# Score masks of a two-block decoder kernel built in 32-row strips instead of whole-array products

## The chip, the cores and the metric

The kernel runs on one core of one Trainium2 chip. The metric is the device time of one execution in microseconds (us), taken as the median of several runs; lower is better. Engine names follow the profile: PE is the matrix engine (PEld its weight loads), DVE the vector engine, ACT the scalar engine, POOL the GpSimd engine, SP the engine that issues most DMAs.

## What is computed

Two blocks follow one another for 32 batch elements of 128 tokens and width 256. Block 0 is cross attention with 16 heads of 64; block 1 is a decoder layer: causal self attention, cross attention (16 heads of 16 each), and an MLP of width 1024. Cut to the lines that matter here:

```
attn = einsum("bhtd,bhsd->bhts", q, k) * scale          # self attention of block 1
attn = where(causal, -inf, attn)                        # triu(ones(T, T), 1)
attn = where(tgt_mask[:, None, None, :], -inf, attn)    # key padding mask, one row per batch element
x = x + einsum("bhts,bhsd->bhtd", softmax(attn), v) @ proj_w + proj_b
...
attn = where(enc_mask[:, None, None, :], -inf, attn)    # cross attention of block 1: key mask only
x = x + einsum("bhts,bhsd->bhtd", softmax(attn), v) @ out_w + out_b
x = x + gelu(layernorm(x) @ mlp1_w + mlp1_b) @ mlp2_w + mlp2_b
```

## The kernel before

The 32 batch elements are taken in 16 pairs. A *turn* works on two pairs at once: block 1 of pair i (stream B) and block 0 of pair i+1 (stream A), interleaved, so that one stream's products fill the other's waits. There is a first turn with stream A alone, a loop of 15 turns with both, and a last turn with stream B alone. Each engine has its own written-out list of steps per turn (the functions `turn`, one per engine), and the engines meet through counting semaphores. The order of the work is therefore fixed by hand in five lists.

All eight PSUM banks are shared out by the table `USES`: one line for each use of a bank in a turn, in the order of PE's list, with the semaphore that says when the bank is free again. `free(name, n, mode)` looks up the use before in the same bank and lets PE wait for its release. So a line of the table is also a wait.

A unit u of block 1's attention is one batch element of one of its two attentions: u = 0, 1 are the self attention of the pair's two elements, u = 2, 3 their cross attention. For each u the steps are:

- `scores(i, u)`: four banks `s`, one for each strip s of 32 rows (two heads of 16 features, split in two products by `p`). First a mask product fills each bank, then 16 products of query and key strips are added. The strips s = 0 to 3 use PE's rows 0 to 31, 32 to 63 and so on.
- DVE's `row_max` takes the maxima of the four banks, PE's `turn_max` turns them, DVE's `put_max` writes them into the query tile.
- `scores_turned(i, u)`: the scores again, with keys on partitions (banks `sT`), for u = 0, 1 with a causal mask product first; ACT's `exps` takes the exponential of each bank.
- `sums` and `weigh` (PE), `recips` and `scale_out` (DVE), `outT_high` (ACT), `outT_low` (DVE), and `attended` (PE) make the output, `residual` (DVE) adds it.

The mask product of `scores` is an identity matrix of 128 x 128 (`identb`, bf16) times the 128 x 128 mask of the batch element, repeated for four heads: 128 x 512, four times for each u. DVE's `masks` makes that mask once a turn: for the self attention the key mask and the causal mask in one tile, and two more small steps (`masked`, `poison`) which `residual` adds. `scores_turned` uses `identb` times `causalT` in the same way.

Block 0's steps carry a 0 in their names: `keys0`, `values0`, `queries0`, `scores0`, `row_max0`, `exps0`, `sums0`, `normalise_probs0`, `turn_probs0`, `keep_turned0`, `weigh0`, `attended0`. Ahead of the first turn POOL builds the constants (`consts_built`) and then issues the parameter DMAs; PE turns those parameters, and ACT and DVE split the weights.

Of the kernel before, what the change touches and what calls it, by code (L numbers as in the profile page):

```python
# [12 lines left out]
BF16 = mybir.dt.bfloat16  # L13
# [5 lines left out]
P = 128  # L19
PAIR = 2  # L20
EPS = 1e-5
MASKED = -3.0e38

MASKED_TURNED = -1.5e38
# [9 lines left out]
    masks_loaded=96, masks=5, ln_stats=12, ln_aggr=6, ln_var=6, rstd=6, xhat=6, xb=6, xT=6, hT=4, h3_hi=2, h3_lo=2,  # L34
# [9 lines left out]
def decoder_kernel(nc, a, out):  # L44
# [15 lines left out]
    with ctx:  # L60
        def sb(name, shape, dt=F32, stack=ctx):
# [6 lines left out]
                   "params_turned", "raw_loaded", "folded", "rows_spread", "rows_folded", "folds_done")})  # L68
# [31 lines left out]
        identb = sb("identb", [P, P], BF16)  # L100
        causal = sb("causal", [P, P], BF16)
        causalT = sb("causalT", [P, P], BF16)
# [45 lines left out]

        masked = sb("masked", [P, 2, PAIR])
        poison = sb("poison", [P, 2, PAIR])  # L150
# [21 lines left out]
        with ExitStack() as stack:  # L172
            stage = sb("stage", [P, 4, 2 * INNER], stack=stack)
            spread_rows = sb("spread_rows", [P, 2, T1, P], stack=stack)
        with ExitStack() as stack:
# [24 lines left out]
            outT = sb("outT", [P, D], stack=stack)  # L200
# [4 lines left out]
        with ExitStack() as stack:  # L205
            sb("below", [P, 13312], stack=stack)
# [15 lines left out]
        use("k2", 0, 4, "k2_done", 1, "B")  # L222
        use("v2", 0, 3, "v2_done", 1, "B")
        use("cT", 0, 0, "c_lo", 2, "A")
        use("xT", 0, 7, "hT", 1, "B")
        use("xT", 1, 4, "hT", 2, "B")
        use("qk", 0, 2, "k1_done", 1, "B")
        use("v1", 0, 4, "v1_done", 1, "B")
        use("qk", 1, 5, "k1_done", 2, "B")
        use("k0", 0, 0, "k0_done", 1, "A")  # L230
        use("s", 0, 7, "nmax", 1, "B")
        use("s", 1, 3, "nmax", 2, "B")
        use("s", 2, 1, "nmax", 3, "B")
        use("s", 3, 2, "nmax", 4, "B")
        use("v0", 0, 6, "v0_done", 1, "A")
        use("k0", 1, 0, "k0_done", 2, "A")
        use("mT", 0, 4, "aug", 1, "B")
        use("x0T", 0, 6, "x0_lo", 1, "A")
        use("sT", 0, 1, "ex", 1, "B")
        use("sT", 1, 4, "ex", 2, "B")  # L240
        use("sT", 2, 7, "ex", 3, "B")
        use("sT", 3, 2, "ex", 4, "B")
        use("s", 4, 6, "nmax", 5, "B")
        use("s", 5, 0, "nmax", 6, "B")
        use("s", 6, 5, "nmax", 7, "B")
        use("s", 7, 3, "nmax", 8, "B")
        use("q0", 0, 4, "q0_done", 1, "A")
        use("sm", 0, 2, "iv", 1, "B")
        use("q0", 1, 7, "q0_done", 2, "A")
        use("mT", 1, 0, "aug", 2, "B")  # L250
        use("pv", 0, 6, "mu", 1, "B")
        use("s0", 0, 2, "exp0", 1, "A")
        use("s0", 1, 4, "exp0", 2, "A")
        use("sT", 4, 0, "ex", 5, "B")
        use("sT", 5, 5, "ex", 6, "B")
        use("sT", 6, 3, "ex", 7, "B")
        use("sT", 7, 7, "ex", 8, "B")
        use("pr", 0, 6, "res", 1, "B")
        use("v1", 1, 0, "v1_done", 2, "B")
        use("s0", 2, 6, "exp0", 3, "A")  # L260
        use("s0", 3, 1, "exp0", 4, "A")
        use("sm", 1, 5, "iv", 2, "B")
        use("xT", 2, 7, "hT", 3, "B")
        use("pv", 1, 0, "mu", 2, "B")
        use("q2", 0, 2, "q_full", 3, "B")
        use("q0", 2, 5, "q0_done", 3, "A")
        use("pr", 1, 4, "res", 2, "B")
        use("k0", 2, 0, "k0_done", 3, "A")
        use("s", 8, 2, "nmax", 9, "B")
# [1444 lines left out]
```

## Time and profile before

| | |
|---|---|
| runs | 1523.38, 1524.73, 1527.31 us; median 1524.73 |
| the profiled execution | 1526.72 us, of which the trace spans 1525.0 |
| busy in the span | PE 1418.9 us (93%), DVE 1031.2 (68%), ACT 781.3 (51%), POOL 383.5 (25%) |
| granted TensorE clock | 0.989 in the mean |
| two of the 15 turns of the loop | 87.68 us and 88.41 us |

The span is counted from the first to the last instruction; 1.7 us lie outside it. A matmul's row gives its start and its duration, and neighbours overlap: what a block of them takes is the distance from its start to the start of the next block. A 4-byte product of plain f32 stands as two records in the trace, so the 16 strip products of one u are 32 records.

### The profile page before, as it was taken

To read this page: it belongs to the slowest core of one execution; us is meant where nothing else is said; L and a number is where in the kernel's file an instruction comes from. 1 tells how busy PE (TensorE), PEld (TensorE's weight loads), DVE (VectorE), ACT (ScalarE), POOL (GpSimd) and SP (SyncE) were. 2 spreads that over 40 slices of the span, in tenths; PEclk is the share of its full clock that TensorE was granted. 3 is DMA by queue.
4 is the path that set the end of the run, shared out by engine and by line. 5 is a ranking of instruction groups with operands and counts; after the bars stand their busy time and mean duration, and the time that the engine had idled before them with its cause. 6 is when DMAs were issued, how large, how long until landed. Compare 5 with 4: busy or idle time off the path is not lost.

```text
span 1525.0 us, 45658 instructions
## 1 busy us (share of the span) xinstructions
PE 1418.9 (93%) x17339; PEld 1210.7 (79%) x17339; DVE 1031.2 (68%) x2389; ACT 781.3 (51%) x1882; POOL 383.5 (25%) x564
## 2 busy tenths in 40 slices
PE   1689999999999999999999999999999999999966
PEld 1667888978888797878888787888888888888845
DVE  3336867677686767677676767768676776858654
ACT  3054646556464644646464555636455464646422
POOL 3012231322323232232223113222312322232300
PEclk9899999999999999999999999999999999999998
DMA  8100000000000000000000000000000000000000
GB/s 221 30 15 17 2 16 10 9 17 2 24 2 23 4 9 17 2 25 2 23 3 9 17 5 21 2 24 2 9 18 9 17 2 24 2 10 2 9 2 8
DMA packets 41704, 25.26 MB, mean 17 GB/s; under 512 B 24221, under 2 KB 40129, under 8 KB 41537
## 3 DMA queue, kind: packets, MB, share of 16 engines
q1 hardware_dynamic: 40928, 22.04, 5.4%
q8 instruction: 159, 2.61, 0.7%
q0 software_dynamic: 608, 0.54, 0.2%
q14 instruction: 9, 0.07, 0.0%
HBM read 18.38 MB, written 4.19 MB: 15 GB/s over the span
## 4 chain that ended last, share of the span: by engine, by line
issue 63%; POOL 20%; PE 11%; DVE 2%; DMA 1%; ACT 1%; POOLq 1%; SPq 0%; DVEq 0%; ACTq 0%
POOL probs L489 7%; PE bank L1244 3%; POOL rstd_t L495 3%; POOL xres L507 3%; POOL k L514 2%; POOL k L522 1%; POOL xres L485 1%; PE bank L1662 1%; POOL rstd_t L477 1%; PE bank L1466 1%; PE bank L1264 1%; PE bank L1384 1%; DMA brow<-in_L_xattn_mlp_b_dram 1%; PE bank L1426 1%; DMA wq<-in_L_xattn_q_w_dram 1%
## 5 line engine op out<-in xcount | busy, mean ns | idle before, releaser
L489 POOL TENSOR_TENSOR probs<-probs,rec 128x512 f32<-128x512 f32 x128 | 133.1, 1040 | 370.3 <-DVE rec L868 369.1
L495 POOL TENSOR_TENSOR rstd_t<-vare,minus_half 128x1 f32<-128x1 f32 x96 | 54.1, 564 | 663.9 <-DVE vare L832 663.9
L939 DVE TENSOR_REDUCE nmax_t<-bank 128x4 f32<-128x512 f32 x256 | 161.8, 685 | 87.3 <-PE bank L1426 85.1
L676 ACT ACTIVATE pts<-bank,key_add 128x512 f32<-128x512 f32 x256 | 154.9, 688 | 73.6 <-PE bank L1456 73.6
L619 ACT ACTIVATE probs<-bank,nmax_t 128x128 f32<-128x128 f32 x512 | 146.4, 383 | 16.1 <-DVE nmax_t L861 16.1
L954 DVE RECIPROCAL recT<-bank 128x256 f32<-128x256 f32 x64 | 112.5, 1757 | 30.9 <-PE bank L1466 29.7
L627 ACT ACTIVATE pts_t<-bank 128x512 f32<-128x512 f32 x128 | 76.8, 600 | 61.5 <-PE bank L1333 60.1
L861 DVE TENSOR_REDUCE nmax_t<-bank 128x4 f32<-128x512 f32 x128 | 86.2, 685 | 21.1 <-PE bank L1324 21.1
L866 DVE TENSOR_REDUCE sum<-probs 128x4 f32<-128x512 f32 x128 | 86.8, 678 | 19.6 <-ACT probs L619 19.6
L593 ACT ACTIVATE k<-bank 128x512 f32<-128x512 f32 x64 | 38.2, 597 | 103.9 <-PE bank L1264 103.4
L987 DVE CAST g_hi<-g_f 128x512 fp32r<-128x512 f32 x64 | 32.9, 514 | 79.1 <-PE bank L1244 53.6
L1426 PEld LDWEIGHTS bank<-k,q 32*128 32x128 f32 x2048 | 62.9, 186 | 27.1 <-issue 27.1
L1344 PE MATMUL bank<-pts_t,v 128*64 128x128 f32 x1024 | 84.2, 285 | 0.0
L634 ACT ACTIVATE oT_hi<-bank 128x256 fp32r<-128x256 f32 x128 | 47.3, 382 | 71.1 <-PE bank L1244 55.6
L1324 PE MATMUL bank<-k,q 64*128 64x128 f32 x1024 | 74.1, 284 | 10.3 <-DVE nmax_t L939 7.1
L1333 PE MATMUL bank<-ident,probs 128*128 128x128 f32 x512 | 80.1, 279 | 1.1 <-POOL probs L489 1.1
L1324 PEld LDWEIGHTS bank<-k,q 64*128 64x128 f32 x1024 | 62.1, 187 | 23.5 <-DVE nmax_t L939 9.9
L601 ACT ACTIVATE q<-bank,fold 128x256 f32<-128x256 f32 x128 | 54.2, 483 | 51.4 <-PE bank L1244 51.4
L1244 PE MATMUL bank<-x_hi,wq_hi 128*128 128x256 f32 x256 | 79.1, 309 | 1.4 <-DVE x_lo L847 1.4
L1244 PE MATMUL bank<-wo_hi,oT_hi 128*128 128x256 f32 x256 | 78.0, 305 | 0.9 <-DVE oT_lo L873 0.9
L1466 PE MATMUL bank<-pts,ones 128*32 128x128 f32 x2048 | 71.2, 278 | 8.1 <-DVE nmax_t L939 3.4
L1456 PEld LDWEIGHTS bank<-q,k 32*128 32x128 f32 x2048 | 63.6, 188 | 17.5 <-issue 17.5
(205 smaller groups left out, 4265.3 us busy)
## 6 DMA issues: line engine op xcount, KB each, us to landing
x_in<-in_x_dram SPq DMA_DIRECT2D x16, 256.0 KB, 3.5
out_dram<-xres SPq DMA_DIRECT2D x32, 128.0 KB, 1.7
c_in<-in_ctx_dram SPq DMA_DIRECT2D x16, 192.0 KB, 3.1
stage<-in_L_xattn_mlp_w_dram SPq DMA_DIRECT2D x2, 1024.0 KB, 6.5
c_in<-in_ctx_dram SPq DMA_DIRECT2D x16, 64.0 KB, 3.2
stage<-in_L_xattn_Wq_dram SPq DMA_DIRECT2D x1, 1024.0 KB, 15.5
stage<-in_L_xattn_Wo_dram SPq DMA_DIRECT2D x8, 128.0 KB, 13.3
m_in<-in_mask_BxS_bf_dram SPq DMA_DIRECT2D x64, 16.0 KB, 6.2
```

What stands on the lines that cost most here:

```text
L489: nc.gpsimd.tensor_tensor(probs0[:, g % 3], probs0[:, g % 3], rec0[:, g % 4, :].unsqueeze(2).to_broadcast([P, 4, T]), ALU.mult) \
L495: nc.gpsimd.tensor_tensor(rstd_t[:, b:b + 1], vare[:, b:b + 1], minus_half[:, b:b + 1], ALU.pow) \
L619: e = nc.scalar.activation(probs0[:, g % 3, h, :], heads("s0", g)[:, h, :], ACT.Exp, bias=nmax0_t[:, g % 4, h:h + 1])
L676: nc.scalar.activation(pts[:, s].rearrange("p h q -> p (h q)"), bank("sT", 4 * u + s)[:], ACT.Exp, bias=key_add[:, u // 2, u % 2:u % 2 + 1 ...
L861: nc.vector.tensor_reduce(nmax0_t[:, g % 4, :], heads("s0", g), AX, ALU.max, negate=True) \
L866: nc.vector.tensor_reduce(sum0_t[:, g % 4, :], probs0[:, g % 3], AX, ALU.add).then_inc(S["sum0"], 1)
L939: nc.vector.tensor_reduce(nmax_t[:, :, s, :, 0], bank("s", 4 * u + s)[:].rearrange("p (t r k) -> p t r k", t=T1, r=2), AX, ALU.max, negate ...
L954: nc.vector.reciprocal(recT[:], bank("sm", u)[:, 0:D]).then_inc(S["iv"], 1)
L1244: m = nc.tensor.matmul(dst, lhs[k][l], rhs[k][r], start=(first and k == 0 and p == 0), stop=(last and k == n - 1 and p == 2))
L1324: m = nc.tensor.matmul(heads("s0", g)[:, c, :], q0[r, c, tok], k0[r, c, tok], start=True, stop=True)
L1344: m = nc.tensor.matmul(bank("pv0", g)[HD0 * l:HD0 * l + HD0, k * T:(k + 1) * T], v0[:, g // 2 % 2, 2 * c + g % 2, :], pts0_t[:, g % 2, c, ...
L1466: m = nc.tensor.matmul(dst[STRIP * s:STRIP * s + STRIP, t * T:(t + 1) * T], values(8 * t + 2 * s + p), pts[:, s, 2 * t + p, :], start=(p = ...
```

## The change

The mask products now run in strips as well.

- **Key mask.** The mask rows of a batch element are the same on all partitions. `scores` takes 32 of them per strip: for strip s, the stationary operand is `lead[r]` (32 x 128, ones in the strip's first row and zeros elsewhere), the moving one `mask_add[r]` (32 x 512). Four products, one for each row group and bank.
- **Causal mask.** `causal_blocks` adds it to four banks in blocks of 32 columns: for each of the four column blocks c and each strip s one product of 32 x 128 (`pick[r, turned, c]`) with 32 x (4 x 32) (`tri[r, turned]`). That is 16 products for `scores` at u = 0, 1, behind the key mask, and 16 for `scores_turned` at u = 0, 1, in place of the four with `causalT`.
- **DVE.** `masks` becomes two steps instead of five, `residual` a plain addition. `scale_out` writes into `recT` itself (the tile `outT` is gone), and `recips` of u waits for `outT_low` of u-1.
- **Constants.** POOL builds `tri_f` and `edge` instead of `causal` and `causalT`, ahead of its parameter DMAs; DVE makes `pick`, `lead` and `tri` from them.
- **Order.** All five lists and the table of banks are written anew.

```diff
-                pe.wait_ge(S["masks"], at("masks", i, 3))
+                pe.wait_ge(S["masks"], at("masks", i, 2))
                 keys = k2 if att else k1
                 for s in range(4):
-                    nc.tensor.matmul(heads("s", 4 * u + s), identb[:], mask_add[:, att, b:b + 1, :].to_broadcast([P, 4, T]),
+                    r = slice(32 * s, 32 * s + 32)
+                    nc.tensor.matmul(heads("s", 4 * u + s), lead[r], mask_add[r, att, b:b + 1, :].to_broadcast([32, 4, T]),
                                      start=True, stop=False)
+                if att == 0:
+                    causal_blocks("s", u, 0)
...
+            def causal_blocks(name, u, turned):
+
+                for c in range(4):
+                    for s in range(4):
+                        r = slice(32 * s, 32 * s + 32)
+                        nc.tensor.matmul(heads(name, 4 * u + s)[:, :, 32 * c:32 * c + 32], pick[r, turned, c],
+                                         tri[r, turned:turned + 1].to_broadcast([32, 4, 32]),
+                                         start=(turned == 1 and c == 0), stop=False)
...
                 if att == 0:
-                    for s in range(4):
-                        nc.tensor.matmul(heads("sT", 4 * u + s), identb[:], causalT[:, None, :].to_broadcast([P, 4, T]),
-                                         start=True, stop=False)
+                    causal_blocks("sT", u, 1)
...
             def masks(i):
                 dve.wait_ge(S["masks_loaded"], at("masks_loaded", i, 96))
-                nc.vector.scalar_tensor_tensor(out=mask_add[:, 0], in0=m_in[:, 0], scalar=MASKED,
-                                               in1=causal[:, None, :].to_broadcast([P, PAIR, T]), op0=ALU.mult,
-                                               op1=ALU.min).then_inc(S["masks"], 1)
-                nc.vector.tensor_scalar(mask_add[:, 1], m_in[:, 1], MASKED, None, ALU.mult) \
-                    .then_inc(S["masks"], 1)
+                nc.vector.tensor_scalar(mask_add[:], m_in[:], MASKED, None, ALU.mult).then_inc(S["masks"], 1)
                 nc.vector.tensor_scalar(key_add[:], km_in[:], MASKED_TURNED, None, ALU.mult).then_inc(S["masks"], 1)
-                dve.wait_ge(S["masks"], at("masks", i, 3))
-                nc.vector.tensor_reduce(masked[:], mask_add[:], AX, ALU.max).then_inc(S["masks"], 1)
-                dve.wait_ge(S["masks"], at("masks", i, 4))
-                nc.vector.tensor_scalar(poison[:], masked[:], 4.0, 0.0, ALU.mult, ALU.mult).then_inc(S["masks"], 1)
...
+        use("s", 4, 5, "nmax", 5, "B")
...
+        use("sT", 0, 5, "ex", 1, "B")
...
+        use("sT", 8, 3, "ex", 9, "B")
...
+        use("s", 15, 3, "nmax", 16, "B")
...
-            pool.wait_ge(S["consts_built"], 15)
+            pool.wait_ge(S["consts_built"], 13)
+            nc.gpsimd.affine_select(out=tri_f[:, 1], in_=tri_f[:, 1], compare_op=ALU.is_ge, fill=MASKED_TURNED, base=0,
+                                    pattern=[[32, 4], [1, 32]], channel_multiplier=-1).then_inc(S["consts_built"], 1)
+
+            pool.wait_ge(S["consts_built"], 14)
+            nc.gpsimd.affine_select(out=tri_f[:, 0], in_=tri_f[:, 0], compare_op=ALU.is_ge, fill=0.0, base=0,
+                                    pattern=[[-32, 4], [0, 32]], channel_multiplier=1).then_inc(S["consts_built"], 1)
...
+            for r in range(0, P, 32):
+                pool.wait_ge(S["consts_built"], 17 + r // 32)
+                nc.gpsimd.affine_select(out=edge[:], in_=edge[:], compare_op=ALU.not_equal, fill=1.0,
+                                        base=-r - 31, pattern=[[31, 2]], channel_multiplier=1) \
+                    .then_inc(S["consts_built"], 1)
+            pool.wait_ge(S["consts_built"], 21)
             for name, (c0, n, ap) in COL.items():
                 pool.dma_start(prow[c0:c0 + n, :], ap.rearrange("(t p) -> t p", p=P)).then_inc(S["params_loaded"], 16)
```

Three places of PE's list show what moved. The first is the loop's stretch from `turn_max(0)` to `scores_turned(0)` and `scores(1)`. Before (rows with REGISTER_ALU or ISA are waits and address steps; L1435 is `turn_max`, L1281 `turn_x0`, L1449 and L1456 `scores_turned`, L1420 and L1426 `scores`):

```order
L1435 MATMUL bank<-ident,nmax_t 128x128 x2
L1281 MATMUL bank<-ident,x_in 128x128 x4
L1236 REGISTER_ALU x2
L1449 MATMUL bank<-causalT,identb 128x512 x4
L1456 MATMUL bank<-q,k 128x128 x16
L1236 REGISTER_ALU x3
L1412 REGISTER_ALU
L1420 MATMUL bank<-mask_add,identb 128x512 x4
L1426 MATMUL bank<-k,q 128x128 x16
```

And now (L1481 `turn_max`, L1464, L1445 and L1472 `scores`, L1315 `turn_x0`, L1445 and L1500 `scores_turned`):

```order
L1481 MATMUL bank<-ident,nmax_t 128x128 x2
L1270 REGISTER_ALU x3
L1455 REGISTER_ALU
L1464 MATMUL bank<-mask_add,lead 128x512 x4
L1445 MATMUL bank<-tri,pick 128x4x32 x16
L1472 MATMUL bank<-k,q 128x128 x16
L1315 MATMUL bank<-ident,x_in 128x128 x4
L1270 REGISTER_ALU x2
L1445 MATMUL bank<-tri,pick 128x4x32 x16
L1500 MATMUL bank<-q,k 128x128 x16
```

`scores(1)` now stands ahead of `turn_x0` and `scores_turned(0)`; only the four transposes of `turn_x0` separate it from `scores_turned(0)`.

The second place is the stretch from `scores_turned(1)` to `sums(1)`. Before (six rows of L1244 are `attended(0)`, L1402 `values1(1)`, L1324 `scores0(1)`, L1466 `sums(1)`):

```order
L1456 MATMUL bank<-q,k 128x128 x16
L1244 MATMUL bank<-mid_hi,o1T_hi 128x256
L1244 MATMUL bank<-mid_lo,o1T_hi 128x256
L1244 MATMUL bank<-mid_hi,o1T_lo 128x256
L1244 MATMUL bank<-mid_hi,o1T_hi 128x256
L1244 MATMUL bank<-mid_lo,o1T_hi 128x256
L1244 MATMUL bank<-mid_hi,o1T_lo 128x256
L1402 MATMUL bank<-wv,h_f 128x256 x2
L1324 MATMUL bank<-k,q 128x128 x8
L1466 MATMUL bank<-pts,ones 32x128 x16
```

And now (L1500 `scores_turned(1)`, L1278 `attended(0)`, L1358 `scores0(1)`, L1510 `sums(1)`):

```order
L1500 MATMUL bank<-q,k 128x128 x16
L1278 MATMUL bank<-mid_hi,o1T_hi 128x256
L1278 MATMUL bank<-mid_lo,o1T_hi 128x256
L1278 MATMUL bank<-mid_hi,o1T_lo 128x256
L1278 MATMUL bank<-mid_hi,o1T_hi 128x256
L1278 MATMUL bank<-mid_lo,o1T_hi 128x256
L1278 MATMUL bank<-mid_hi,o1T_lo 128x256
L1358 MATMUL bank<-k,q 128x128 x8
L1510 MATMUL bank<-pts,ones 32x128 x16
```

`values1(1)` has left this stretch; it stands ahead of `turn_max(0)` now.

The third place is `turn_max(2)` and what follows. Before (L1420 and L1426 are `scores(3)`, L1456 is `scores_turned(2)`):

```order
L1435 MATMUL bank<-ident,nmax_t 128x128 x2
L1236 REGISTER_ALU
L1412 REGISTER_ALU
L1420 MATMUL bank<-mask_add,identb 128x512 x4
L1426 MATMUL bank<-k,q 128x128 x16
L1236 REGISTER_ALU
L1456 MATMUL bank<-q,k 128x128 x16
```

And now (L1367 is `turn_probs0(1)`, L1500 `scores_turned(2)`, L1464 and L1472 `scores(3)`):

```order
L1481 MATMUL bank<-ident,nmax_t 128x128 x2
L1270 REGISTER_ALU
L1367 MATMUL bank<-ident,probs 128x128 x4
L1500 MATMUL bank<-q,k 128x128 x16
L1270 REGISTER_ALU x2
L1455 REGISTER_ALU
L1464 MATMUL bank<-mask_add,lead 128x512 x4
L1472 MATMUL bank<-k,q 128x128 x16
```

`scores_turned(2)` and `scores(3)` have changed places, and only `turn_probs0(1)` stands between `turn_max(2)` and `scores_turned(2)`.

## Rows read from the trace of the kernel before

**Rows 1.** Two whole turns by window: length, then busy PE, PEld, DVE, ACT, POOL, clock.

```profile
213.36:301.04 87.68, 86.03 (x1078) 73.58 (x1078) 63.02 (x147) 47.81 (x118) 23.20 (x34) 1.00 0.05 12
741.15:829.56 88.41, 86.23 (x1078) 73.52 (x1078) 62.99 (x147) 47.83 (x118) 23.27 (x34) 1.00 0.05 12
```

**Rows 2.** PE's waits over seven turns (213.36 to 829.56): total, times, longest.

```profile
PE bank L1281 <- ACT v L610: 5.1, 7, 0.7
PE bank L1377 <- DVE h_f L906: 3.6, 8, 0.5
PE bank L1324 <- DVE nmax_t L939: 3.3, 7, 0.5
PE bank L1466 <- issue: 1.6, 3, 0.7
```

**Rows 3.** PE in order of time, units 0, 2 and 3: start, duration, line, tiles, count.

```profile
748.03 1.17 PE L1426 MATMUL bank<-k,q 32*128 32x128 f32 x32
749.13 0.50 PE L1271 MATMUL bank<-wv_hi,cT_hi 128*128 128x512 f32 x1
...
782.93 0.38 PE L1435 MATMUL bank<-ident,nmax_t 128*128 128x128 f32 x2
783.14 1.03 PE L1420 MATMUL bank<-mask_add,identb 128*128 128x512 bf16 x4
784.10 1.17 PE L1426 MATMUL bank<-k,q 32*128 32x128 f32 x32
785.10 1.07 PE L1456 MATMUL bank<-q,k 32*128 32x128 f32 x32
```

**Rows 4.** PE in order of time: whole-array f32 products, and the fastest strips.

```profile
741.42 1.98 PE L1384 MATMUL bank<-h_f,wqk 128*128 128x128 f32 x16
743.24 1.03 PE L1402 MATMUL bank<-wv,h_f 128*128 128x256 f32 x4
...
709.22 1.08 PE L1466 MATMUL bank<-pts,ones 128*32 128x128 f32 x32
710.11 1.06 PE L1466 MATMUL bank<-pts,v 128*32 128x128 f32 x32
```

**Rows 5.** PE in order of time: four transposes, then a mask block.

```profile
752.93 0.66 PE L1281 MATMUL bank<-ident,x_in 128*128 128x128 f32 x4 [0.74 <-ACT v L610]
753.46 1.02 PE L1449 MATMUL bank<-causalT,identb 128*128 128x512 bf16 x4
```

**Rows 6.** PE in order of time: from attended(0) (its first row) to sums(1).

```profile
766.23 0.38 PE L1244 MATMUL bank<-mid_hi,o1T_hi 128*128 128x256 f32 x1
...
767.06 1.13 PE L1402 MATMUL bank<-wv,h_f 128*128 128x256 f32 x4
768.12 1.16 PE L1324 MATMUL bank<-k,q 64*128 64x128 f32 x16
769.22 0.64 PE L1466 MATMUL bank<-pts,ones 128*32 128x128 f32 x16
```

**Rows 7.** ACT and DVE in order of time: the steps that answer those products.

```profile
755.60 2.42 ACT L676 ACTIVATE pts<-bank,key_add 128x512 f32<-128x512 f32 x4 [1.38 <-PE bank L1456]
...
749.22 2.48 DVE L939 TENSOR_REDUCE nmax_t<-bank 128x4 f32<-128x512 f32 x4 [1.30 <-PE bank L1426]
...
783.35 0.88 DVE L946 SCALAR_TENSOR_TENSOR q<-bank,halves,q 128x256 f32<-128x256 f32 x2
```

**Rows 8.** PE in order of time, in the last turn: the mask block of unit 2.

```profile
1476.09 1.02 PE L1420 MATMUL bank<-mask_add,identb 128*128 128x512 bf16 x4 [0.84 <-DVE xres L973]
```

**Rows 9.** The start: POOL's constants and DMAs, and what waits for them.

```profile
2.16 0.28 POOL L454 TENSOR_SCALAR_AFFINE_SELECT causalT<-causalT 128x128 bf16<-128x128 bf16 x1
...
2.99 1.17 POOL L464 TENSOR_SCALAR_AFFINE_SELECT firsts<-firsts 128x2 f32<-128x2 f32 x4
4.53 0.75 POOL L469 DMA_DIRECT2D pts<-in_L_xattn_gamma_dram  x1 [0.37 <-POOL firsts L464]
...
22.39 0.29 PE L1654 MATMUL bank<-ident,pts 36*128 36x36 f32 x1 [22.39 <-DMA brow<-in_L_xattn_mlp_b_dram]
```

More of the change, by code:

```diff
@@ L1024, in turn @@
                     put_max(i, 0)
+                    keep_values1(i, 1)
+                    row_max(i, 1, 0)
                 if mode != LAST:
@@ L1068, in turn @@
                     row_max(i, 2, 3)
-                    split_queries(i, 3)
+                if mode != LAST:
+                    row_max0(j, 4)
+                if mode != PRE:
+                    put_max(i, 2)
                 if mode != LAST:
@@ L1354, in attended0 @@
                 if n == 0:
-                    nc.tensor.matmul(bank("w0")[:], identb[:], causal[:, 0:1].to_broadcast([P, 2 * D]), start=True, stop=False)
+                    nc.tensor.matmul(bank("w0")[:], lead[:], pick[:, 0, 0, P - 1:P].to_broadcast([P, 2 * D]), start=True, stop=False)
                 w = [(W["wo"][0][:, 4 * half + k, :], W["wo"][1][:, 4 * half + k, :]) for k in range(4)]
@@ L1536, in turn @@
                 if mode != PRE:
+                    values1(i, 1, mode)
                     turn_max(i, 0, mode)
+                    scores(i, 1, mode)
                 if mode != LAST:
@@ L1550, in turn @@
                     turn_max(i, 1, mode)
+                    sums(i, 0, mode)
                     weigh(i, 0, mode)
@@ L1567, in turn @@
                 if mode != PRE:
[L1568 removed]
+                    queries2(i, 0, mode)
                 if mode != LAST:
@@ L1571, in turn @@
                 if mode != PRE:
+                    attended(i, 1, mode)
+                if mode != LAST:
+                    queries0(j, 3, mode)
+                if mode != PRE:
                     scores(i, 2, mode)
-                    turn_x(i, 2, 1, mode)
                 if mode != LAST:
@@ L1576, in turn @@
                 if mode != PRE:
-                    queries2(i, 1, mode)
+                    turn_x(i, 2, 1, mode)
                 if mode != LAST:
                     turn_probs0(j, 0, mode)
-                    queries0(j, 3, mode)
+                    scores0(j, 2, mode)
                 if mode != PRE:
+                    queries2(i, 1, mode)
                     turn_max(i, 2, mode)
+                if mode != LAST:
+                    turn_probs0(j, 1, mode)
+                if mode != PRE:
+                    scores_turned(i, 2, mode)
                     scores(i, 3, mode)
-                    scores_turned(i, 2, mode)
-                if mode != LAST:
-                    scores0(j, 2, mode)
-                    turn_probs0(j, 1, mode)
-                    values0(j, 1, mode)
-                if mode != PRE:
-                    sums(i, 2, mode)
                 if mode != LAST:
@@ L1611, in turn @@
                 if mode != LAST:
+                    weigh0(j, 3, mode)
+                if mode != PRE:
+                    attended(i, 2, mode)
+                if mode != LAST:
                     attended0(j, 0, mode)
-                    weigh0(j, 3, mode)
-                    turn_probs0(j, 4, mode)
                     values0(j, 2, mode)
+                    turn_probs0(j, 5, mode)
+                    values0(j, 3, mode)
                 if mode != PRE:
```

488 lines of the change are left out of this document (244 added, 244 removed).

## The prediction

> **What bounds the kernel now.** I read the windows first, then PE's waits, then PE's rows in order of time. In the windows the reader is to see that a turn of 87.7 to 88.4 us holds 86.0 to 86.2 us of busy PE, at the full level of the granted clock, while DVE has 63 us, ACT 48 and POOL 23 [rows 1]. From 213.36 to 829.56 there are seven turns, so 88.03 us each. PE is the bound: whatever its list loses in the loop comes off the time, unless another engine's answer is late instead.
>
> The waits of PE say how near the others are. Each turn has 0.73 us before `turn_x0` (its bank is freed by `keep_values0`), 0.47 before `scores0(2)` (bank freed by `row_max`) and 0.45 before `turn_x`; in three turns of seven a stall of about 0.5 named "issue" comes on top [rows 2]. That is all the slack there is.
>
> **The mask blocks, old price.** A mask block of four products, 128 x 512 in bf16, takes 783.14 to 784.10, which is 0.96 us or 0.24 for each product [rows 3]. The turned one is of the same kind. A turn has six: four in `scores`, two in `scores_turned`, 5.76 us together.
>
> **New price of the key mask.** The same 512 columns go through four row groups at once. No row shows bf16 strips, so I bound them. Below: perfect overlap, 0.24. Above: no overlap, 0.96. The nearest row is the f32 strip block: 32 records in 1.10 us (748.03 to 749.13), eight rounds of four, 0.137 a round [rows 3]; one f32 record on the whole array takes 1.82/16 = 0.114 [rows 4]. Four side by side thus cost 1.21 times one. I take 0.24 x 1.21 = 0.29.
>
> **New price of the causal blocks.** Sixteen records of 128 columns, four rounds. By columns alone a round is a quarter of 0.24, so 0.24 for the block: the lower bound. Sixteen records at the pace of f32 row strips (1.10/32 = 0.034) give 0.55: the upper bound with overlap; without any, 16 x 0.06 = 0.96. The fastest records of this kernel come 0.89/32 = 0.028 us apart (709.22 to 710.11) [rows 4]. I take that pace, since nothing here shows PE issuing faster: 16 x 0.028 = 0.45.
>
> The Trainium skill, "TensorE: Matmul & The Clock Gate", section "Wait — 56ns, not 53.3ns?", speaks against this change: without hardware decoding each matmul costs the sequencer about 62 ns, however small it is. By that, an estimate from the page, sixteen records would be 0.99 us. The trace disagrees for f32 strips: 28 ns each.
>
> **Sum for PE.** Four key masks at 0.29 and four causal blocks (two in `scores`, two in `scores_turned`) at 0.45 are 2.96 against 5.76: 2.8 us less work a turn. With causal blocks at 0.24 it would be 3.6; at 0.55, and 0.34 for the key mask, 2.2.
>
> **The waits that the new order brings.** PE's list was rewritten, and four places leave too little between a product and the answer that PE needs. The measures are: an answer begins 1.19 us after a strip block begins (749.22 against 748.03); each of the four `row_max` or `exps` takes 0.6 to 0.65 (2.48 and 2.42 for four); release costs about 0.04 (783.35 against 782.93 + 0.38) [rows 3, 7].
>
> - `scores_turned(0)` now takes for its first bank the one that `scores(1)` filled (bank 5), so it waits for `row_max(1, 0)`, and only `turn_x0`, 0.53 us [rows 5], covers it: 1.19 + 0.65 + 0.04 - 1.10 - 0.53 = 0.25.
> - `sums(1)` needs all four `exps(1)`. `values1(1)` has left this stretch, so behind `scores_turned(1)` stand only `attended(0)`, 0.83, and `scores0(1)`, 1.10 [rows 6]: 1.19 + 2.42 + 0.04 - 1.10 - 0.83 - 1.10 = 0.62.
> - `scores_turned(2)` needs `put_max(2)`, which starts 0.42 after `turn_max` and lasts 0.88 [rows 3, 7]. Between them now stand `turn_max` itself, 0.21, and four transposes, 0.53: 0.42 + 0.88 + 0.04 - 0.74 = 0.60. Before, `scores(3)` covered it.
> - `scores(3)` now follows `scores_turned(2)` directly, and its last bank (3) is the first one of `scores_turned(2)`, freed by `exps(2, 0)`: 1.19 + 0.65 + 0.04 - 1.00 = 0.88.
>
> Behind `scores(3)` the same pattern recurs once more, weaker (`scores0(3)` on the bank of `exps(3, 0)`, with `weigh0(1)` between): 0.2, an estimate. Together 2.5 us. What waits behind them on PE is everything, as its list is in order. In return two old waits go: `turn_x0` no longer takes the bank of `keep_values0`, and `scores0(2)` stands later: 1.2 us [rows 2]. Net 1.3 us more waiting. I hold it between 0.6 (DVE and ACT answer earlier than in the rows) and 2.4 (further places of 0.2 to 0.3 that I found just covered, such as `attended(0)` and `scores_turned(3)`).
>
> So a turn loses 2.8 - 1.3 = 1.5 us, and 15 turns 22.5 us.
>
> **The other edits.** `masks` sheds three DVE steps, `residual` gets simpler, and `recips` waits for `outT_low` of the unit before; DVE is idle 25 us of a turn [rows 1] and `recips` comes after that step in its list anyway. I cost these at nothing: PE's own products are the cover. If PE waited for `masks`, their price would show before `scores(0)`, where no wait stands now. The last turn has no stream A; there the mask block of unit 2 follows a wait [rows 8], so it lies on the path, and that of unit 3 behind it: 2 x 0.67, I take 1.4 less (0 to 2.8). The start gets longer: POOL adds two selects of 0.28 and four chained ones (1.17, and a gap of 0.37) ahead of its parameter DMAs, less one memset. The last of these DMAs ends the wait of PE's first product at 22.39 [rows 9], and weight splitting stands behind it. I add 2.0 (0 to 2.5: the DMAs may land at the same time, if they were held by others).
>
> **The sum.** The profiled execution took 1526.7 us, 1525.0 of them in the span. 1526.7 - 22.5 - 1.4 + 2.0 = 1504.8. It stands 2.0 above the median of the runs, so the forecast for the median is 1502.8; I say 1503.
>
> **Rivals.**
>
> 1. *Strips at column pace.* If a causal block costs 0.24, a turn loses 3.6 - 1.3 = 2.3, 15 turns 34.5: 1491. With the net waiting at 0.6 as well, 3.0 a turn: 1480. For it: records can follow each other closely where row groups differ. Against: none here are under 0.028 apart. Chance 0.17.
> 2. *The waits eat it all.* PE's work falls by 2.8, but other engines' answers set the turn. At a net 2.8 more waiting the result is about 1525. For it: old waits were 1.7 us a turn, so the slack is thin, and every wait named above depends on PE being faster. Against: DVE and ACT are idle 25 and 40 us a turn. Chance 0.07.
> 3. *Slower: bf16 strips do not overlap.* If the strips' records run one after the other, key mask and causal block cost 0.96 each: 4 x 1.92 = 7.68 against 5.76, 1.9 more, with the waits 3.2 a turn: 1525 + 48 = 1573. It turns the sign once key mask and causal block together pass (5.76 - 1.3)/4 = 1.1 us; I have 0.74. For it: no row shows bf16 strips or their weight loads. Against: f32 strips overlap nearly fully [rows 3]. Chance 0.05.
> 4. *Slower: short records one after the other.* If the key masks overlap, but the sixteen short records of a causal block follow each other no faster than on the whole array, a quarter of 0.24 each, the block is 0.96 and 1.25 with the key mask: 5.0 against 5.76, 0.8 less work, 1.3 more waiting: 0.5 more a turn, 1533. For it: no row shows records under 0.028 apart, and these are the shortest of the kernel. Against: 32 longer ones take 0.89 [rows 4]. Chance 0.02. The rule of the Trainium skill above (same page and section) would make this case.
>
> **How the numbers follow.** The forecast has 0.69. Its own range, work 2.2 to 3.2 less and waiting 0.6 to 1.6 more in the likelier pairings, is 0.7 to 2.4 a turn: 1489 to 1515. For 8 in 10 I reach down over the first rival, to 1480, and up to 1517. A measurement of this kernel cannot tell less than 0.3%, 4.6 us, from no change. Faster by more: forecast and first rival, 0.86. Within: the second, 0.07. Slower: third and fourth, 0.07.
>
> **What would show it.** In the profile after, turns of about 86.5 us. PE rows: key mask to causal block 0.29 apart, causal block to strips 0.45; the same distances at 0.24, or at 0.96, mean the first or the third rival. Waits of PE before `sums(1)` (for `exps`), `scores_turned(2)` (for `put_max`) and `scores(3)` (for `exps`), 0.6 to 0.9 each, and none before `turn_x0`. The first parameter DMA at about 6.5 instead of 4.5. The forecast is wrong if the mask blocks cost as much as before, or if PE's waiting grows by more than 2.8 us a turn.

## The result, and the profile after

| | before | after |
|---|---|---|
| median of the runs | 1524.06 us (4 runs) | 1479.13 us (4 runs, 1477.31 to 1482.75) |
| profiled execution, span | 1526.72, 1525.0 us | 1479.84, 1478.1 us |
| mean turn of the loop, 14 turns | 87.9 us | 85.2 us |
| last turn, to PE's end | 80.0 us | 75.6 us |

The ratio is 0.9705, with an interval from 0.968 to 0.9729. The kernel became faster by 45 us; the forecast had said 22. (The turns are the distances of the first transposes of the context, from 123.8 to 1354.5 and from 121.9 to 1314.7; the last turn is what is left to PE's last product, less one more loop turn.)

Two turns of the changed kernel by window, in the columns of [rows 1]:

```profile
718.49:803.65 85.16, 81.56 (x1134) 72.91 (x1134) 63.33 (x145) 47.53 (x118) 22.97 (x33) 1.00 0.05 12
803.65:888.80 85.15, 81.56 (x1134) 72.91 (x1134) 63.32 (x144) 47.52 (x118) 22.96 (x33) 1.00 0.05 12
```

PE's busy time fell from 86.0 to 81.6 us, though it issues 56 more products a turn, and 3.6 us of a turn are idle now in place of 1.7 to 2.2 (in the mean of 14 turns 3.62 against 1.79). PE's waits over seven turns (207.1 to 803.7), which answer to [rows 2]; L1464 is the key mask, L1445 the causal block, L1500 the strips of `scores_turned`, L1358 `scores0`, L1411 `turn_x`, L1278 `attended`:

```profile
PE bank L1464 <- DVE q L939: 7.1, 7, 1.0
PE bank L1500 <- ACT pts_t L646: 4.4, 7, 0.6
PE bank L1445 <- DVE nmax_t L947: 3.3, 7, 0.5
PE bank L1358 <- issue: 3.2, 14, 0.3
PE bank L1411 <- DVE h_f L914: 2.9, 7, 0.4
PE bank L1500 <- issue: 2.0, 7, 0.3
PE bank L1278 <- DVE o1T_lo L973: 1.3, 7, 0.2
```

`turn_x0`'s wait is gone, and so are the stalls named "issue" inside `sums(1)`; `scores(3)` (L1464), `scores_turned(2)` (L1500) and `scores_turned(0)` (L1445) wait instead. The mask blocks in order of time, unit 0, and the three new waits:

```profile
725.85 0.39 PE L1464 MATMUL bank<-mask_add,lead 32*128 32x512 bf16 x4
726.08 0.39 PE L1445 MATMUL bank<-tri,pick 32*128 32x128 bf16 x16
726.30 1.11 PE L1472 MATMUL bank<-k,q 32*128 32x128 f32 x32
727.35 0.50 PE L1305 MATMUL bank<-wv_hi,cT_hi 128*128 128x512 f32 x1
...
733.60 0.40 PE L1445 MATMUL bank<-tri,pick 32*128 32x128 bf16 x16 [0.48 <-DVE nmax_t L947]
...
759.89 1.17 PE L1500 MATMUL bank<-q,k 32*128 32x128 f32 x32 [0.62 <-ACT pts_t L646]
762.08 0.40 PE L1464 MATMUL bank<-mask_add,lead 32*128 32x512 bf16 x4 [1.02 <-DVE q L939]
```

From start to start the key mask takes 0.23 us and the causal block 0.22, where a whole-array block took 0.96 [rows 3]. Eight blocks make 1.8 us a turn against 5.76 for six. A row here merges all the records of a block, and inside it they do not follow each other evenly. In the window from 726.07 to 726.09 four records of the causal block have started, in 726.07 to 726.13 still four, in 726.07 to 726.15 eight:

```profile
726.08 0.22 PE L1445 MATMUL bank<-tri,pick 32*128 32x128 bf16 x4
...
726.08 0.28 PE L1445 MATMUL bank<-tri,pick 32*128 32x128 bf16 x8
```

In the trace the single starts are 726.078, 726.080, 726.084 and 726.087, then 726.133: four records within 0.01 us, and the next round of four 0.056 us after the first. The 14 ns a record that the experiments speak of are the mean over such rounds.

### The profile page after: what moved, and what is told of

It reads as the page before. It is cut to its first block, busy times and chain, and to the rows that moved or that the text cites. A ratio compares the mean times of both kernels' runs of the same rounds, so it can differ in the third digit from the quotient of the medians.

```text
span 1478.1 us, 47408 instructions
## 1 busy us (share of the span) xinstructions
PE 1346.3 (91%) x18219; PEld 1201.1 (81%) x18235; DVE 1039.2 (70%) x2363; ACT 776.2 (53%) x1882; POOL 380.8 (26%) x570
## 4 chain that ended last, share of the span: by engine, by line
issue 65%; POOL 19%; PE 10%; DVE 3%; DMA 1%; ACT 1%; POOLq 1%; SPq 0%; DVEq 0%; ACTq 0%
POOL probs L510 7%; PE bank L1278 3%; POOL xres L528 3%; POOL rstd_t L516 3%; POOL xres L506 1%; POOL k L535 1%; POOL k L543 1%; POOL rstd_t L498 1%; PE bank L1700 1%; PE bank L1510 1%; DMA wq<-in_L_xattn_q_w_dram 1%; PE bank L1298 1%; PE bank L1358 1%; PE bank L1305 1%; PE bank L1418 1%
## 5 line engine op out<-in xcount | busy, mean ns | idle before, releaser
L638 ACT ACTIVATE probs<-bank,nmax_t 128x128 f32<-128x128 f32 x512 | 143.1, 392 | 5.5 <-DVE nmax_t L877 5.5
L954 DVE SCALAR_TENSOR_TENSOR q<-bank,halves,q 128x256 f32<-128x256 f32 x128 | 56.1, 480 | 64.4 <-PE bank L1481 64.4
L1500 PE MATMUL bank<-q,k 32*128 32x128 f32 x2048 | 74.4, 282 | 14.5 <-ACT pts_t L646 9.4
L1378 PE MATMUL bank<-pts_t,v 128*64 128x128 f32 x1024 | 84.7, 286 | 2.6 <-ACT probs L638 1.7
L1358 PE MATMUL bank<-k,q 64*128 64x128 f32 x1024 | 74.6, 284 | 10.0 <-issue 6.8
L1367 PE MATMUL bank<-ident,probs 128*128 128x128 f32 x512 | 81.9, 283 | 1.5 <-POOL probs L510 1.5
L1500 PEld LDWEIGHTS bank<-q,k 32*128 32x128 f32 x2048 | 64.6, 188 | 21.8 <-DVE q L954 13.9
L1358 PEld LDWEIGHTS bank<-k,q 64*128 64x128 f32 x1024 | 63.8, 188 | 22.4 <-issue 9.8
L889 DVE TENSOR_TENSOR oT_lo<-bank,oT_hi 128x256 fp32r<-128x256 f32 x128 | 52.1, 418 | 39.6 <-ACT oT_hi L653 36.4
L1278 PE MATMUL bank<-wo_hi,oT_hi 128*128 128x256 f32 x256 | 77.8, 304 | 1.7 <-DVE oT_lo L889 1.3
L669 ACT ACTIVATE qf<-bank,fold 128x128 f32<-128x128 f32 x128 | 39.9, 363 | 74.3 <-PE bank L1418 46.8
L1298 PE MATMUL bank<-cT_hi,wk_hi 128*128 128x256 f32 x256 | 74.3, 301 | 2.1 <-DVE cT_hi L870 1.8
L1278 PE MATMUL bank<-x_hi,wq_hi 128*128 128x256 f32 x256 | 74.9, 292 | 1.6 <-DVE x_lo L863 1.6
```

The source lines that it names most:

```text
L638: e = nc.scalar.activation(probs0[:, g % 3, h, :], heads("s0", g)[:, h, :], ACT.Exp, bias=nmax0_t[:, g % 4, h:h + 1])
L1278: m = nc.tensor.matmul(dst, lhs[k][l], rhs[k][r], start=(first and k == 0 and p == 0), stop=(last and k == n - 1 and p == 2))
L1298: m = nc.tensor.matmul(dst[:, t * TOK:(t + 1) * TOK], w, c, start=(k == 0), stop=(k == len(terms) - 1))
L1358: m = nc.tensor.matmul(heads("s0", g)[:, c, :], q0[r, c, tok], k0[r, c, tok], start=True, stop=True)
L1500: m = nc.tensor.matmul(heads("sT", 4 * u + s)[:, 2 * t + p, :], keys[r, p, t, tok], q1[r, b, p, t, :], start=(att == 1), stop=(att == 1 or ...
```

## The experiments

Theory P, after the result: the blocks cost what the rows show, 3.96 us less work a turn, and the new order gives back 1.3. Its main rival, O: the strips gain what I forecast and the new order gives the rest. Twelve kernels ran.

| kernel | median, us | ratio to before, interval |
|---|---|---|
| old_masks_new_order | 1584.31 | 1.0388 (1.0366 to 1.041) |
| strips_old_order | 1479.32 | 0.9703 (0.9674 to 0.9731) |
| causal_twice | 1537.41 | 1.0076 (1.0042 to 1.011) |
| strip_by_strip | 1478.25 | 0.9695 (0.9668 to 0.9722) |
| causal_twice_lone | 1498.16 | 0.9816 (0.9792 to 0.9841) |
| old_masks_new_order_lone | 1559.1 | 1.0211 (1.0185 to 1.0237) |
| after_lone | 1479.62 | 0.9704 (0.9678 to 0.9731) |
| halves_lone | 1487.46 | 0.9749 (0.9722 to 0.9777) |
| old_order_late_last | 1475.95 | 0.9679 (0.9659 to 0.9699) |
| old_order_values_first | 1528.51 | 1.0015 (0.9979 to 1.005) |
| old_order_few_rows | 1459.53 | 0.9574 (0.9553 to 0.9594) |
| after_late_last | 1471.39 | 0.9648 (0.9625 to 0.967) |

**Masks and order apart.** The change has two halves, the masks and the lists with their banks. Each was run with the old form of the other.

```diff
 # old_masks_new_order: the kernel before, with
-use(...) table and the four turn() lists of before
+use(...) table and the four turn() lists of the change
 # strips_old_order: the changed kernel, with the table and the lists of before
```

> The kernel before, its whole-array mask blocks kept, with the banks and the four engines' lists of the changed kernel. Theory P (price): the drop of 45 us comes from the mask blocks alone, 8 at 0.22 to 0.23 us a turn for 6 at 0.96, which is 3.96 us a turn, and the new order costs some 1.4 us of waiting a turn. Then this kernel is slower than the kernel before: 1524 + 15 x 1.4 = 1545 at most, 1525 at least if the longer blocks cover the new waits; mask blocks 0.96 each. Rival O (order): the strips gain what I forecast, 2.8 us a turn or less, and the new order gives the rest; then 1500 to 1515.

> The changed kernel with the banks and the four engines' lists of the kernel before: only the masks differ from before. Theory P: 3.96 us less PE work a turn, 15 turns: 1524 - 59 = 1465 if no wait grows, up to 1485 if the old waits (1.9 us a turn) grow by as much as 1.3. Key mask and causal block 0.22 to 0.24 apart. Rival O: the strips alone gain less than half of the 45 us: 1500 to 1510.

The strips in the old order reach 1479.32, the same as the change: the order gives nothing to the 45 us, and O falls. An undisturbed turn is 84.7 us there against 87.7 before: PE is busy 82.6 us of it against 86.0, and idle 2.1 against 1.7.

```profile
293.37:378.12 84.75, 82.62 (x1136) 72.94 (x1134) 61.73 (x144) 47.84 (x118) 23.07 (x33) 1.00 0.05 12
```

The new order with the old masks is 60 us slower than the kernel before, far outside both theories. One part of it was the first sign of something that I had not looked for: 13 of its turns have a stall of up to 1.7 us in the middle of the products of `sums(1)` (L1467 there), where nothing is waited for. Its waits name it (200 to 1430: total, times, longest):

```profile
PE bank L1467 <- issue: 14.6, 13, 1.7
```

**A causal block by itself.**

```diff
 if att == 0:
     causal_blocks("s", u, 0)
+    causal_blocks("s", u, 0, again=True)
```

> The changed kernel with every causal block issued twice: 4 blocks of 16 records more a turn, 64 records. The causal mask is added twice. Theory P: a block lies wholly on PE's path and costs what the rows show, 0.22 us: 4 x 0.22 x 15 = 13 us more, 1492. Rival H (the distance of the rows hides a part that PE pays elsewhere, as my forecast of 0.45 would have it): 27 us more, 1506. Rival A (absorbed by the waits behind the blocks, 3.3 us a turn): within 4 us of 1479.

58 us more, not 13, and more than any of the three said. The doubled blocks themselves cost what P says: 32 records in 0.44 (755.35 to 755.79 in that trace). The rest stands further on. PE of this kernel in order of time, from `scores0(1)`:

```profile
774.12 1.16 PE L1358 MATMUL bank<-k,q 64*128 64x128 f32 x16 [0.49 <-issue]
775.33 0.86 PE L1512 MATMUL bank<-pts,ones 128*32 128x128 f32 x22
778.50 0.52 PE L1512 MATMUL bank<-pts,ones 128*32 128x128 f32 x9 [2.32 <-issue]
```

After 22 of the 32 records of `sums(1)` PE stops for 2.32 us; `sums` has its waits ahead of the first record and none between. The DMA queues in two windows, 766 to 776 and 776 to 778.6 (queue, packets, MB, share):

```profile
q1 hardware_dynamic: 1294, 0.13, 9.0%
...
q8 instruction: 1, 0.02, 2.3%
q1 hardware_dynamic: 32, 0.00, 0.6%
```

For ten microseconds 1294 small packets run (0.13 MB) and not one instruction transfer. 1004 of the packets are the next turn's masks, 512 of 128 bytes and 492 of 1 byte; most others belong to the loads before them. When they end, an instruction transfer of 16 KB begins, and PE goes on. The kernel before had a weaker form of it: the stall "issue" of [rows 2] is of the same place.

```profile
770.37 0.65 PE L1466 MATMUL bank<-pts,ones 128*32 128x128 f32 x16 [0.51 <-issue]
```

So theory F: a turn's list of PE is brought in by 16 KB transfers as PE goes along, the one that is due about 20 us into a turn is held behind the mask loads, and whether PE runs dry depends on how far it has come when they end. Short records with a weight load each use up the list quickly. The Trainium skill, "Runtime: NRT & Kernel Launch", section "Instruction fetch mechanics", says that engines refill their instruction memory in 16 KiB blocks by DMA and that crossing into the next block is mostly hidden. The transfers agree in size; here one was not hidden. That the transfer is PE's own is inferred; no row names the engine that it serves. The times speak for it. Six of the traces (the kernel before, causal_twice, and four of the kernels with one half of the change) have 51 stalls of over 0.5 us named "issue" inside a block between 200 and 1430 us. In every one PE goes on 1.2 to 1.6 us after the end of an instruction transfer, and that transfer began in the last 2.5 us of the mask packets or as they ended. The other traces, the changed kernel's among them, have no such stall.

**One strip after another.**

```diff
-for c in range(4):
-    for s in range(4):
+for s in range(4):
+    for c in range(4):
```

> The changed kernel with the 16 records of a causal block in another order: the four of one strip after each other, then the next strip. Same records, same columns. Theory R (the pace of 14 ns comes from four row groups working side by side, so that neighbours in the list must be of different groups): a strip's four records take 4 x 0.053 = 0.21 us, and a block up to 0.85: 0.63 x 4 x 15 = 38 us more at most, 1500 to 1517. Rival I (PE starts such records every 14 ns whatever their group, or each group has its own queue): 1479, block 0.22 to 0.27.

My theory R falls: the time is the same, and so is the block, 0.22:

```profile
724.21 0.43 PE L1445 MATMUL bank<-tri,pick 32*128 32x128 bf16 x16
724.43 1.15 PE L1472 MATMUL bank<-k,q 32*128 32x128 f32 x32
```

Four records of one strip in a row do not hold up the next strip's. The single starts speak for a queue of each group's own, though no row names a record's group: they fall into four chains side by side, each with steps of 0.055 to 0.067 us. With the other list four start within 0.01 us, so a fixed pace of 14 ns, the first form of rival I, is excluded. The list need not alternate between the groups.

**The mask loads taken away.** In four kernels the loads of later turns bring the masks of one partition only, so nearly all small packets are gone and everything else stays.

```diff
-sp.dma_start(m_in[:, m, b, :], m_v[m][i, b:b + 1, :].to_broadcast([P, T]))
+sp.dma_start(m_in[0:1, m, b, :], m_v[m][i, b:b + 1, :].to_broadcast([1, T]))
...
-sp.dma_start(km_in[:, m, :], km_v[m][i], ...)
+sp.dma_start(km_in[0:1, m, :], km_v[m][i][0:1], ...)
```

> The kernel with every causal block twice (1537 us), but from the second turn on the masks are loaded for one partition only; the other partitions keep the masks of the first turn, so the later loads are left out. In the run with every causal block twice PE stopped in the middle of the products of sums(1), 2.3 us in most turns, where no semaphore is waited for, and an instruction transfer of 16 KB began at that moment, right after the small packets of the mask loads had ended. Theory F (PE's instruction transfer is held up by the mask loads): with the small packets gone the stall goes, and what is left is the price of 4 x 16 records, 0.22 us each: 1479 + 13 = 1492, within 5. Rival L (the stall belongs to the longer list of PE, or to the double blocks themselves): 1530 to 1540.

> The whole-array mask blocks in the changed kernel's order (1584 us), with the same one-partition loads; the masks of later turns are left out. There a turn was 91.9 us, with a stall of 1.4 us inside sums(1) and 0.4 before values1. Theory F: the stall inside sums(1) goes, 1.4 x 15 = 21 us: 1563, within 6. Rival W (PE waits there for the exps, and the products of the stall are only misplaced): 1580 to 1586.

> The changed kernel itself with the one-partition loads; the masks of later turns are left out. Theory F: the changed kernel's turns show no stall inside sums(1), its transfer comes just in time, so nothing changes: 1476 to 1480. Rival H (the mask loads also cost where nothing shows, in the short waits named issue, 0.7 us a turn): 1466 to 1470.

> The changed kernel with one-partition loads (the masks of later turns left out) and every causal block in 32 records of 64 columns (16 of a row by four heads) in place of 16 of 128: the same columns. Theory C (the block goes at the pace of columns, four row groups side by side): no change, 0.22 a block: 1476 to 1482. Rival N (a record has a least price: the 14 ns a record of the changed kernel are already the pace of issuing): 0.45 a block, 0.22 x 4 x 15 = 13 us more: 1492. What lies between gives the pace of short records: 32 records at 10 ns would be 0.32 a block, 1485.

The stall is gone in both kernels that had it: 1537 became 1498, 1584 became 1559 (1563 expected). The first is 6 us above F's number; its usual turn is 86.10 against 85.17, 0.93 more for 64 records, which is 14 us and P's price, and three turns are 1.6 longer. Those three are the turns of the loop in whose course the granted clock stood at 0.50, its lower level (166.34 to 169.75, 1115.24 to 1118.66 and 1289.32 to 1292.74); they make the other 5 us. The changed kernel does not move, as F said: its own transfer comes just in time. In 737.6 to 746.5 of its trace there are 1035 small packets and no instruction transfer; from 746.5 to 748 there is one, and PE, in the middle of `weigh(1)`, does not stop.

```profile
q1 hardware_dynamic: 1035, 0.06, 6.5%
...
q8 instruction: 1, 0.02, 4.0%
q1 hardware_dynamic: 32, 0.00, 1.0%
```

The halves show the pace: 32 records of 64 columns take 0.23, 7 ns each, and the strips behind them 0.07 more than behind 16 records (1.12 against 1.05).

```profile
726.51 0.39 PE L1465 MATMUL bank<-mask_add,lead 32*128 32x512 bf16 x4
726.74 0.41 PE L1446 MATMUL bank<-tri,pick 32*128 32x64 bf16 x32
726.97 1.19 PE L1473 MATMUL bank<-k,q 32*128 32x128 f32 x32
728.09 0.50 PE L1305 MATMUL bank<-wv_hi,cT_hi 128*128 128x512 f32 x1
```

An undisturbed turn is 0.24 us longer than that of after_lone (85.46 against 85.23), 4 us in 15 turns. One turn, of 87.00, is 1.5 longer still, with the granted clock at 0.50 from 1019.92 to 1023.33. The other 3 of the 8 us lie ahead of the loop and in the last turn, 1.4 and about 2 in the two profiled executions; why is open. Theory C holds for the block.

**Waits in another sequence, and a better kernel.** With the strips, the old order waits 0.71 at `turn_x0` and 0.60 at `scores(1)`. PE of strips_old_order, and DVE's step that frees the bank:

```profile
730.68 0.66 PE L1314 MATMUL bank<-ident,x_in 128*128 128x128 f32 x4 [0.71 <-ACT v L631]
...
733.22 0.40 PE L1463 MATMUL bank<-mask_add,lead 32*128 32x512 bf16 x4 [0.60 <-DVE x_lo L868]
...
732.01 0.69 DVE L868 TENSOR_TENSOR x_lo<-bank,x_hi 128x512 fp32r<-128x512 f32 x1 [1.12 <-ACT x_hi L600]
```

```diff
 # scores (late_last; the same idea in scores_turned)
-for s in range(4):
-    free("s", 4 * u + s, mode)
-pe.wait_ge(S["q_split"], ...)
 ... waits for the keys and the masks
+for s in LATE_S[u]:      # u = 1 of the old order: queries, banks 1, 2, 3, and 0 last
+    q_split or free("s", 4 * u + s, mode)
 # values_first: also, on ScalarE
 keep_keys0(j, 0)
+keep_values0(j, 0)
 keep_keys0(j, 1)
-keep_values0(j, 0)
 # few_rows: also, in the loads from the second turn on
-sp.dma_start(m_in[:, m, b, :], ...to_broadcast([P, T]))
+sp.dma_start(m_in[0:P:32, m, b, :], ...to_broadcast([4, T]))
```

> The new masks in the old order (1479 us), with PE's waits ahead of scores and scores_turned in another sequence: what has long been done is waited for first, what comes late last (in scores(1) the bank that x0_low frees, in scores_turned(0) the bank of turn_max). In that kernel's trace x0_low ends at 732.70 and scores(1) begins at 733.22, though an answer usually reaches PE in 0.04: theory W (each further wait that stands behind the late one in PE's list takes its own time, some 0.09 us, though it is met): 0.4 us less a turn, 1473. Rival S (the signal itself comes that late): 1479.

> The kernel with the late waits last, and on ScalarE keep_values0(0) ahead of the second keep_keys0 (PE makes the values first, and turn_x0 waited 0.71 us for their bank while ScalarE had been idle for 3.4 us). Theory W: turn_x0 begins 0.7 earlier, scores_turned(0) 0.3 earlier, as it then waits for put_max(0): 0.3 us a turn, 4.5 us less than the kernel with the late waits last, 1468. Rival B (the wait comes back whole further on): 1473.

> The same, and from the second turn on the key masks are loaded into the four partitions that the strips read (0, 32, 64, 96) in place of 128; the rows of the others meet zeros. Theory F: 496 fewer small packets a turn ahead of PE's instruction transfer, so the turns of 85.4 us (about one in four, 0.7 longer, stall inside sums(1)) become like the others: 2 to 3 us less, 1465. Rival K (the 512 one-byte packets of the transposed key mask that remain hold the transfer up alone): no change, 1468.

> The changed kernel with the same edit of PE's waits alone (in scores_turned(0) the bank that row_max(1, 0) frees is waited for last, in scores(3) the last bank and the queries). Theory W: 0.2 us less before scores_turned(0) and 0.1 before scores(3), 0.3 x 15 = 5 us: 1474. Rival S: 1479.

The late wait last: in the old order x_lo now ends at 732.79 and `scores(1)` follows 0.15 later, not 0.52.

```profile
732.94 0.40 PE L1467 MATMUL bank<-mask_add,lead 32*128 32x512 bf16 x4 [0.22 <-DVE x_lo L870]
732.10 0.69 DVE L870 TENSOR_TENSOR x_lo<-bank,x_hi 128x512 fp32r<-128x512 f32 x1 [1.11 <-ACT x_hi L602]
```

Six waits, met already, stood behind the late one. PE's sequencer takes them in four steps, 0.09 us from each to the next: the late wait is taken at 732.74, and the steps behind it (lines 1269, 1454 and 1459) at 732.84, 732.93, 733.02 and 733.12. Together they are the 0.37 that went. W's mechanism holds, with its 0.09 a step. Its sum is clear in the changed order only, 1471.39 (turns of 84.83 against 85.17); in the old order undisturbed turns went from 84.7 to 84.4, but more of them have the stall, and the 3 us are within the two intervals.

The values first: 1528.51 where I expected 1468. PE did get to `turn_x0` earlier, and so ran dry earlier, in `scores_turned(1)`. Its waits in 14 turns (200 to 1430), and one turn in order of time:

```profile
PE bank L1503 <- issue: 45.8, 14, 4.4
...
760.87 0.88 PE L1503 MATMUL bank<-q,k 32*128 32x128 f32 x19
766.15 1.23 PE L1503 MATMUL bank<-q,k 32*128 32x128 f32 x13 [4.40 <-issue]
```

The DMA queues of that turn tell why: 755 to 763.5, then 763.5 to 766.2.

```profile
q1 hardware_dynamic: 1005, 0.07, 6.8%
...
q8 instruction: 1, 0.02, 2.1%
q1 hardware_dynamic: 58, 0.00, 1.0%
```

The stall costs more than its own length. While PE stands still the granted clock falls to its lower level, here from 765.69 to 772.51 (its column is the third from the end; 0.50 is 1.2 GHz):

```profile
765.69:772.51 6.82, 6.36 (x39) 5.17 (x38) 2.59 (x9) 3.46 (x8) 1.50 (x3) 0.50 0.01 2
```

In 11 of the 14 turns the clock stood at 0.50 for a while; PE is busy 1.5 to 3.2 us longer in them than in the other three.

The last edit keeps the kernel's meaning whole: the strips use one mask row each, rows 0, 32, 64 and 96, so four partitions are loaded for 128. It takes 69 us off: 1459.53, a ratio of 0.9574 (0.9553 to 0.9594) to the kernel before, against 0.9705 for the change. The mean turn goes from 89.09 to 84.07 us, and 3.2 of these 5.0 us are PE's idle time; the granted clock stays at 1.00 from 200 to 1390 us. In the same stretch of its turn (723 to 731.5) two instruction transfers pass:

```profile
q1 hardware_dynamic: 568, 0.00, 3.0%
q8 instruction: 2, 0.03, 1.6%
```

I had expected 3 us of it, from one turn in four; F was right and its size depends on PE's place in the list. The remaining one-byte packets (rival K) do not hold it up: the first of the two transfers begins at 726.06, amid 546 small packets that run from 723.8 to 728.6. That is the best kernel of the study.

## Why the prediction was wrong in size

- **PE is the bound, and the mask blocks lie on its path.** Right. The old price (0.96) and the count (six blocks) held.
- **The new prices: this step failed.** I took 0.45 for the causal block, at 0.028 us a record, "since nothing here shows PE issuing faster", and 0.29 for the key mask, from f32 strips. They measure 0.22 and 0.23. The mechanism of the change was right; the two terms were too large, by 0.23 and 0.06, four times each: 1.2 us a turn, 17 us in 15 turns of the 24 that the forecast was off. The 28 ns were no pace of issuing but a mean over f32 rounds, of strips of 32 columns (128*32) where the change has strips of 32 rows. The trace of before shows PE issuing faster inside those very rows [rows 4]: in the window from 709.20 to 709.24 four records have started, 6 to 7 ns apart, and until 709.34 no fifth.

```profile
709.22 0.32 PE L1466 MATMUL bank<-pts,ones 128*32 128x128 f32 x4
```

  A round of four bf16 records starts after the one before it by a time that goes with the columns: 0.029 us at 64, 0.056 at 128, and 0.227 at 512, from the key mask to the causal block. That is 0.43 to 0.45 ns a column each time, with the granted clock at 1.00. The first rival had this price for the causal block; its chance of 0.17 was too small. The factor of 1.21 for strips side by side, from f32, does not hold for bf16.
- **The rule of the Trainium skill** ("TensorE: Matmul & The Clock Gate", section "Wait — 56ns, not 53.3ns?"), 62 ns a record without hardware decoding and, by the estimate, 0.99 us a block, is not seen here: 16 records take 0.22. The least distance of about 25 ns that the same section gives for small matmuls is not a bound either where they fall on four row groups.
- **The waits.** Too small in sum. Net 1.3 us a turn was forecast; PE's idle time grew by 1.8, from 1.79 to 3.62. The turn is 2.7 us shorter, as if 3.96 less work had been paid with 1.3, and that agreement is luck: PE's busy time fell by 4.5, 0.6 more than the mask blocks' 3.96, and no run takes these 0.6 apart. By place: `scores_turned(2)` 0.62 (0.60 said), `scores(3)` 1.02 (0.88), `scores0(3)` 0.19 (0.2), `scores_turned(0)` 0.48 (0.25; 0.19 with the late wait last), none before `turn_x0`. `attended(0)` and `scores_turned(3)`, found just covered, wait 0.18 and 0.25. Wrong: `sums(1)` does not wait (0.62 said); `scores0(1)` and `attended(0)` ahead of it wait 0.27 and 0.18, which covers it. At `scores_turned(2)` the profile names a bank that ScalarE frees, at 759.90, when `put_max` had ended at 759.74; so the agreement there is partly chance. At `scores(3)` it names the queries' split and not the bank of `exps(2, 0)`; ScalarE's step ends within 0.2 us of it, and putting that wait last gained little.
- **The last turn.** 4.4 less, not 1.4 (0 to 2.8 were the bounds). From start to start the six old blocks take 6.6 us there and the eight new ones 1.9, which is 4.7 less; so about all six seem to lie on the path, not two, though no run takes the last turn apart. One old block took 1.80 us there (1454.51 to 1456.31 in the trace of before): behind waits of 2.65 and 1.06 us PE ran at the lower level of the granted clock (0.50, which is 1.2 GHz).
- **The start.** 2.0 more was forecast, and the parameter DMAs did begin 2.2 us later, but the last of them landed no later: PE's first product had it at 21.70 (22.39 before, [rows 9]).

```profile
6.72 0.75 POOL L490 DMA_DIRECT2D pts<-in_L_xattn_gamma_dram  x1 [0.37 <-POOL edge L485]
...
21.70 0.29 PE L1692 MATMUL bank<-ident,pts 36*128 36x36 f32 x1 [21.70 <-DMA brow<-in_L_xattn_mlp_b_dram]
```

  The first turn's first product starts between 64.8 and 69.4 us in the profiles of these kernels with either set of constants, so 2 us at the start cannot be told from one profile. The loop began 1.9 us earlier than before (121.9 against 123.8). So the profiled executions, 1504.8 forecast and 1479.84 measured, are 25.0 apart: 18.1 in the turns, 3.0 in the last turn, 3.9 ahead of the loop.
- **The rivals.** The first gave 1491, and 1480 with net waiting of 0.6. That the latter lies next to the measured 1479 is luck: the waiting was 1.8, and the cheaper key masks, the shorter busy time, the last turn and the start made up for it. The second (waits eat it all) needed 2.8 us of new waiting; it was 1.8. The third and fourth (no overlap) fell by the rows. The stall on PE's own list was in none of them, though [rows 2] had its trace, 0.5 us in three of seven turns, which I counted as slack and did not follow up.

The new order costs the old masks 34 us without the stall (1559 against 1525), but the strips only about 0.5 us a turn. An undisturbed turn of old_masks_new_order_lone tells most of it:

```profile
487.42:577.76 90.34, 86.49 (x1079) 74.01 (x1078) 65.43 (x148) 47.65 (x118) 23.12 (x33) 1.00 0.04 11
```

PE is idle 3.85 us there against 1.65 in an undisturbed turn before [rows 1], with the waits of the changed kernel (1.02 before `scores(3)`, 0.62 before `scores_turned(2)`, 0.47 before `scores_turned(0)`): 2.2 us a turn, 33 us in 15. With the strips the new order adds 1.5 us of idle time as well (3.6 against 2.1), but there PE is busy 1.1 us less than in the old order (81.56 against 82.62). What stays open: why PE's busy time falls with the order there, and the 3 us of the halves outside the loop.

## What to carry to other kernels

Price a block of row strips by its columns per row group, not by the number of records or by the pace of strips in another type, and leave the cheap end a real chance where no row excludes it. When PE gets faster, look at what feeds its list: a stall named "issue" in the middle of a block without waits, with an instruction transfer in the DMA queues at its end, can cost more than any semaphore, and here it was cured at the loads in front of that transfer. Put waits that are met early ahead of the late one.

## What was not expected of the hardware

- Records on four row groups followed each other at 14 ns (128 columns) and 7 ns (64 columns) in the mean, each with a weight load of its own, whether neighbours in the list were of one group or of four. With neighbours of four groups, four started within 0.01 us and the next four 0.056 or 0.029 us after them.
- Some 1000 packets of 128 bytes and less, 0.07 MB, kept an instruction transfer waiting; PE stood still for up to 4.40 us a turn, and the granted clock stood at 0.50 for a while in 11 of 14 such turns. Loading 4 rows in place of 128 took 69 us off a kernel of 1528.
- Each step in which PE's sequencer took waits that were met already cost 0.09 us when it stood behind the late one.
